# Scan gates in a new order, five gather buffers for the second weight, and another order of loads and sums ahead of the up projection

### What does this kernel compute?

```python
# layer 0; x is (8, 4096, 1024) float32
def attn(x):
    h = layernorm(x)                          # with gains and biases
    v = h @ Wv + bv
    log_f, log_i = log_sigmoid(h @ Wf + bf), log_sigmoid(h @ Wi + bi)
    o = sigmoid(h @ Wo + bo)
    F = cumsum(log_f)
    scores = exp(log_i[j] + F[i] - F[j])      # causal, j <= i
    scores = scores / (scores.sum(-1) + 1e-6)
    x = x + o * (scores @ v)
    m = layernorm(x) @ W1 + b1                # 1024 x 3072
    m = square(where(m > 0, m, 0.01 * m))
    return x + m @ W2 + b2
def compose(logits, A, B):                    # top 32 of 256, rank 64
    vals, idx = top_k(logits, 32)
    return einsum('k,kir,kro->io', softmax(vals), A[idx], B[idx])
x = x + layernorm(attn(layernorm(x)))
W1c, W2c = compose(fc1...), compose(fc2...)   # 1024 x 4096, 4096 x 1024
x = x + layernorm(gelu(layernorm(x) @ W1c) @ W2c)
```

### What does the change do?

Scan: in tiles k = 0, 4, 8, ... the denominator matmuls stand behind the state product, no longer ahead of num. The second broadcast (gate_bc with 1) stands behind proj_o. VectorE and ScalarE do their second half of the gates (gates4 with 1) in the following tile, VectorE behind the update of ab, ScalarE behind the tanh; VectorE takes the denominator only after the product with the output gate.

Second weight: blk2 has five buffers instead of three. The two new ones lie where both buffers of xt1, xt2 and xt4 come later, so sum_x(0, ...) and the transposing loads of the first x block move behind the last gather and into the last step. load_w1 and sum_w1 stand earlier. quad6 of the first group waits for two sums instead of three, and quad7 for the third.

```diff
@@ -188,7 +188,7 @@
 
 
     resw2 = arena("resw2", 16 * D, BF16, 0)
-    blk2 = [arena(f"blkb{p}", 4096, BF16, 32 + 8 * p) for p in range(3)]
+    blk2 = [arena(f"blkb{p}", 4096, BF16, (32, 40, 48, 72, 80)[p]) for p in range(5)]
     stg2 = [arena(f"stgb{p}", 2048, F32, (120, 136, 144, 128, 152)[p]) for p in range(5)]
     tb1, tb2, tb4 = (arena(f"tb{p}", 4096, BF16, (120, 128, 112)[p]) for p in range(3))
     cr, cu, cw = ([arena(f"c{n}{p}", 512, F32, 88 + 4 * i + 2 * p) for p in range(2)] for i, n in enumerate("ruw"))
@@ -292,7 +292,7 @@
     s_x1s = [sem(f"s_x1s{p}") for p in range(2)]
     s_xns = [sem(f"s_xns{p}") for p in range(2)]
     s_stg2 = [sem(f"s_stgb{p}") for p in range(5)]
-    s_blk2 = [sem(f"s_blkb{p}") for p in range(3)]
+    s_blk2 = [sem(f"s_blkb{p}") for p in range(5)]
     s_r2 = sem("s_r2")
     s_p1, s_p2, s_p3, s_p4, s_p5, s_p6, s_p7 = (Later(s_x[p], 16 * len(range(p, NT, XR))) for p in range(7))
     s_cr, s_cu, s_cw, s_c11 = (Later(s_stg[p], 16 * 4) for p in range(4))
@@ -473,12 +473,12 @@
             for p in range(2):
                 e.wait_ge(s_x1s[p], 16 * 16)
                 e.wait_ge(s_xns[p], 16 * 16)
-            for q in range(4, 8):
+            for q in range(6, 10):
                 e.wait_ge(*s_p4.at(q))
-                load_xT(0, q - 4)
-            for q in range(8, 12):
-                e.wait_ge(*s_p4.at(q))
-                load_w1((q - 8) // 2, q % 2)
+                load_w1((q - 6) // 2, q % 2)
+            e.wait_ge(s_blk2[0], 32 * 4)
+            for n in range(4):
+                load_xT(0, n)
             e.wait_ge(*s_p3.at(16))
             for h in range(2):
                 load_w1(2, h)
@@ -555,9 +555,9 @@
 
             def gather_a2(q):
                 for i in range(2):
-                    e.indirect_dma_start(blk2[q % 3][:, i * 2048:(i + 1) * 2048], None, a2t_d,
+                    e.indirect_dma_start(blk2[q % 5][:, i * 2048:(i + 1) * 2048], None, a2t_d,
                                          bass.IndirectOffsetOnAxis(idxh[:, 0:1], 0),
-                                         element_offset=(q * 2048 + i) * 2048).then_inc(s_blk2[q % 3], 16)
+                                         element_offset=(q * 2048 + i) * 2048).then_inc(s_blk2[q % 5], 16)
 
             def add_b2(u):
                 e.wait_ge(s_xr[u % 2], 16 * (u // 2 + 1))
@@ -649,13 +649,15 @@
                         gather_a2(1)
             e.wait_ge(s_f2, NT)
             gather_a2(2)
+            gather_a2(3)
             rstd1(mv4[0], s_var4, NT - 1, s_rs4)
-            for q in range(3, 16):
-                e.wait_ge(*s_p4.at(q - 2))
+            gather_a2(4)
+            for q in range(5, 16):
+                if q == 5:
+                    rstd1(mv3[1], s_var3, NT, s_rs3)
+                e.wait_ge(*s_p4.at(q - 4))
                 gather_a2(q)
-                if q == 3:
-                    rstd1(mv3[1], s_var3, NT, s_rs3)
-                if q == 5:
+                if q == 6:
                     rstd1(mv4[1], s_var4, NT, s_rs4)
             for n in range(NT):
                 u = n ^ 1
@@ -839,8 +841,6 @@
             e.wait_ge(s_bp, 2)
             for k in range(NT):
                 j = COMP0[k]
-                if k % 4 == 0:
-                    gate_den(k // 4)
                 num(k)
                 if j < COMP0[k + 1]:
                     compose(j)
@@ -849,17 +849,19 @@
                     gate_cols((k + 1) // 4)
                 if k + 1 < NT:
                     state(k)
+                    if k % 4 == 0:
+                        gate_den(k // 4)
                     if k % 4 == 3:
                         gate_bc((k + 1) // 4, 0)
                     proj_v(k + 1)
-                    if k % 4 == 3:
-                        gate_bc((k + 1) // 4, 1)
                 if j < COMP0[k + 1]:
                     compose(j)
                 if k % 4 == 2 and k + 2 < NT:
                     gate_z((k + 2) // 4)
                 if k + 1 < NT:
                     proj_o(k + 1)
+                    if k % 4 == 3:
+                        gate_bc((k + 1) // 4, 1)
             for j in range(NLOOP, 64):
                 compose(j)
 
@@ -921,7 +923,7 @@
                 mm.then_inc(*done.up())
 
             def raw(q, h, o):
-                return lambda k: blk2[q % 3][:, (8 * h + k) * 256 + o:(8 * h + k) * 256 + o + 128]
+                return lambda k: blk2[q % 5][:, (8 * h + k) * 256 + o:(8 * h + k) * 256 + o + 128]
 
             def cols(t):
                 return lambda k: t[:, k * 128:(k + 1) * 128]
@@ -931,7 +933,7 @@
                 return lambda c: t[:, o + c * 512:o + c * 512 + 128]
 
             def prod1(q):
-                e.wait_ge(s_blk2[q % 3], 32 * (q // 3 + 1))
+                e.wait_ge(s_blk2[q % 5], 32 * (q // 5 + 1))
                 if q < 2:
                     e.wait_ge(s_r2, 2)
                 if q >= 2:
@@ -1010,7 +1012,7 @@
                 J = quad(G, i)
                 e.wait_ge(*s_c21.at(J - 1))
                 if i == 0:
-                    e.wait_ge(*s_xs.at(4 * G + 3))
+                    e.wait_ge(*s_xs.at(4 * G + (3 if G else 2)))
                 if G == 0 and i % 4 == 0:
                     e.wait_ge(*s_ws1.at(i + 2))
                 prod(bY[J % 2], 512, wtile(5, i), xop(G)[5], True, s_p6)
@@ -1022,6 +1024,8 @@
 
             def quad7(G, i):
                 J = quad(G, i)
+                if G == 0 and i == 0:
+                    e.wait_ge(*s_xs.at(3))
                 if G == 0 and i % 4 == 0:
                     e.wait_ge(*s_ws1.at(i + 3))
                 e.wait_ge(*s_cu.at(J + 1))
@@ -1324,6 +1328,15 @@
                 if k >= 1:
                     v.wait_ge(s_S, k)
                 v.scalar_tensor_tensor(ab, stS, egc, psC, op0=ALU.mult, op1=ALU.add).then_inc(s_acc, 1)
+                if k % 4 == 0 and k:
+                    gates4(k // 4, 1)
+                if k % 4 == 3 and k + 1 < NT:
+                    gates2((k + 1) // 4)
+                if k + AHEAD < NT:
+                    stats(k + AHEAD)
+                v.wait_ge(s_th, k + 1)
+                v.wait_ge(s_acc, k + 1)
+                v.scalar_tensor_tensor(ab, ob, 1.0, ab, op0=ALU.add, op1=ALU.mult).then_inc(s_gt, 1)
                 if k % 4 == 0:
                     v.wait_ge(s_dnm, k // 4 + 1)
                     v.tensor_copy(dq[(k // 4) % 2], psE[:, 280:288]).then_inc(s_dnc, 1)
@@ -1335,13 +1348,6 @@
                 v.tensor_scalar(d[:, 1:2], d[:, 0:1], 2.0, 2e-6, op0=ALU.mult, op1=ALU.add).then_inc(*dv.up())
                 v.wait_ge(*dv.now())
                 v.reciprocal(d[:, 2:3], d[:, 1:2]).then_inc(s_rd, 1)
-                if k % 4 == 3 and k + 1 < NT:
-                    gates2((k + 1) // 4)
-                if k + AHEAD < NT:
-                    stats(k + AHEAD)
-                v.wait_ge(s_th, k + 1)
-                v.wait_ge(s_acc, k + 1)
-                v.scalar_tensor_tensor(ab, ob, 1.0, ab, op0=ALU.add, op1=ALU.mult).then_inc(s_gt, 1)
                 if k + 1 < NT:
                     v.wait_ge(s_sm, k + 1)
                     v.scalar_tensor_tensor(stS, stS, dec, psC, op0=ALU.mult, op1=ALU.add)
@@ -1356,8 +1362,6 @@
                 v.scalar_tensor_tensor(xs[k % XR], ab, d[:, 2:3], xs[k % XR], op0=ALU.mult, op1=ALU.add).then_inc(s_xb, 1)
                 if k + 1 < NT:
                     evac_v(k + 1)
-                if k % 4 == 3 and k + 1 < NT:
-                    gates4((k + 1) // 4, 1)
                 if k % 4 == 2 and k + 2 < NT:
                     gates1((k + 2) // 4)
 
@@ -1421,11 +1425,11 @@
 
             def sum_a2(q, h):
                 k3 = lambda t: t.rearrange("p (k m) -> p k m", k=8)
-                b = blk2[q % 3].rearrange("p (k m) -> p k m", k=16)
+                b = blk2[q % 5].rearrange("p (k m) -> p k m", k=16)
                 a11, a21, a12, a22 = b[:, 0:8, 0:128], b[:, 0:8, 128:256], b[:, 8:16, 0:128], b[:, 8:16, 128:256]
                 s1, s2, s4 = (k3(t) for t in sA[q % 2])
                 if h == 0:
-                    v.wait_ge(s_blk2[q % 3], 32 * (q // 3 + 1))
+                    v.wait_ge(s_blk2[q % 5], 32 * (q // 5 + 1))
                     if q >= 2:
                         v.wait_ge(*s_p6.at(q - 1))
                         v.wait_ge(*s_p5.at(q - 1))
@@ -1546,6 +1550,7 @@
                     v.wait_ge(*s_xs.at(4 * G + 1))
                     v.tensor_tensor(b12, b22, b12, op=ALU.subtract).then_inc(*s_xs.up())
                 if i == 2:
+                    v.wait_ge(*s_xs.at(4 * G + 1))
                     if G:
                         v.wait_ge(*s_p6.at(quad(G, 0)))
                     v.tensor_tensor(t2, b22, t1, op=ALU.subtract).then_inc(*s_xs.up())
@@ -1604,10 +1609,16 @@
                     sum_a2(0, 1)
                 if q + 1 < 16:
                     sum_a2(q + 1, 0)
+                else:
+                    sum_x(0, 0)
+                    sum_x(0, 2)
                 add_w(q)
                 add_22(q)
                 if q + 1 < 16:
```

(15 more changed lines are left out.)

### Where does the old version spend its time?

One profiled execution on the slowest core, in us unless ns is written; L12 is line 12 of the kernel. 1 busy time (PEld: TensorE's weight loads), 2 busy tenths in 40 slices (PEclk: granted clock), 3 DMA queues, 4 the chain that ended last, 5 costly groups with the idle time before them and its releaser, 6 DMA issues.

```text
span 2284.5 us, 32385 instructions; the slowest of 8 cores (2268.4 to 2284.5 us)
## 1 busy us (share of the span) xinstructions
PE 2186.1 (96%) x10292; PEld 992.9 (43%) x10292; DVE 1397.3 (61%) x2199; ACT 808.3 (35%) x1091; POOL 364.3 (16%) x443
## 2 busy tenths in 40 slices
PE   7799999999689999999999999999999999999997
PEld 3344444444234444444444444444444444444443
DVE  4657666665556566567566664666565676555564
ACT  4543333322444344345345311044444441111111
POOL 1222211211123223223313411000000000000000
PEclk8999999999799999999999999999999999999999
DMA  8676556556984434444434879573634554544543
GB/s 226 183 179 140 130 125 145 130 120 186 276 147 147 134 106 135 139 111 129 130 85 144 219 162 209 132 190 93 157 102 111 157 157 175 184 152 183 181 161 116
DMA packets 232248, 347.76 MB, mean 152 GB/s; under 512 B 103185, under 2 KB 168721, under 8 KB 225425
## 3 DMA queue, kind: packets, MB, share of 16 engines
q1 hardware_dynamic: 210482, 272.28, 40.2%
q0 software_dynamic: 14688, 56.63, 13.4%
q10 hardware_dynamic: 6912, 16.78, 1.9%
HBM read 252.85 MB, written 109.05 MB: 158 GB/s over the span
## 4 chain that ended last, share of the span: by engine, by line
PE 85%; DMA 6%; DVE 3%; issue 2%; ACT 1%; POOL 1%; SPq 0%; DVEq 0%; ACTq 0%; POOLq 0%
PE psA L919 8%; PE psC L919 8%; PE psD L744 7%; PE psA L899 7%; PE psC L882 7%; PE psB L899 6%; PE psC L1046 6%; PE psA L1046 6%; PE psB L669 5%; PE psA L669 4%; PE psD L919 3%; PE psE L919 3%; PE psD L882 3%; PE psE L882 3%; PE psE L1046 2%
## 5 line engine op out<-in xcount | busy, mean ns | idle before, releaser
L744 PE MATMUL psD<-blk,resw 128*128 128x512 bf16 x896 | 205.9, 384 | 3.9 <-issue 3.0
L528 POOL TENSOR_TENSOR mva<-mva,powc 128x1 f32<-128x1 f32 x64 | 46.5, 727 | 988.3 <-DVE mva L1161 988.3
L882 PE MATMUL psC<-h2T,w1a_b 128*128 128x512 bf16 x768 | 176.4, 383 | 21.6 <-DMA h2T<-h2row 21.6
L899 PE MATMUL psA<-w2a_b,mT 128*128 128x512 bf16 x768 | 172.0, 384 | 5.8 <-ACT mT L1845 3.8
L1451 DVE SCALAR_TENSOR_TENSOR prel<-prel 128x512 f32<-128x512 f32 x192 | 131.9, 707 | 62.0 <-ACT prel L1840 62.0
L899 PE MATMUL psB<-w2a_b,mT 128*128 128x512 bf16 x768 | 168.4, 379 | 0.0
L744 PEld LDWEIGHTS psD<-blk,resw 128*128 128x128 bf16 x896 | 88.4, 99 | 112.6 <-issue 9.2
L1920 ACT ACTIVATE pb<-pb,mva 128x1024 f32<-128x1024 f32 x32 | 39.7, 1241 | 261.5 <-POOL mva L530 261.5
L882 PEld LDWEIGHTS psC<-h2T,w1a_b 128*128 128x128 bf16 x768 | 75.6, 99 | 114.7 <-issue 27.4
L669 PE MATMUL psA<-wv_b,hT 128*128 128x512 bf16 x512 | 118.3, 385 | 4.5 <-ACT wv_b L1702 4.5
L899 PEld LDWEIGHTS psA<-w2a_b,mT 128*128 128x128 bf16 x768 | 75.5, 99 | 99.7 <-issue 11.2
(11 more groups left out here) (278 smaller groups left out, 3884.9 us busy)
## 6 DMA issues: line engine op xcount, KB each, us to landing
g_scr<-gst SPq DMA_DIRECT2D x64, 512.0 KB, 3.4
gT<-g_scr SPq DMA_DIRECT2D x16, 2048.0 KB, 7.7
xs<-x SPq DMA_DIRECT2D x32, 512.0 KB, 5.7
xb_scr<-xs SPq DMA_DIRECT2D x32, 512.0 KB, 5.7
xa<-xb_scr SPq DMA_DIRECT2D x32, 512.0 KB, 4.5
xr<-xb_scr SPq DMA_DIRECT2D x32, 512.0 KB, 3.5
xo<-x SPq DMA_DIRECT2D x32, 512.0 KB, 4.3
x_scr<-x SPq DMA_DIRECT2D x32, 512.0 KB, 5.1
```

What stands on the lines that cost most here:

```text
L528: e.tensor_tensor(m[:, 3:4], m[:, 2:3], powc[:, 0:1], op=ALU.pow).then_inc(*po.up())
L744: mm = e.matmul(cbank(j), resw[:, (i // 4) * 8192 + q * 512 + (i % 4) * 128:(i // 4) * 8192 + q * 512 + (i % 4 + 1) * 128], blk[n % 2][:, ...
L882: mm = e.matmul(fcb[j % 4], w1a_b[:, c * HA + fb * 128:c * HA + (fb + 1) * 128], h2T[g % 2][:, c * 512:(c + 1) * 512], start=(c == 0), sto ...
L899: mm = e.matmul(psAB[u % 2][:, n * 512:(n + 1) * 512], mT[:, fb * 512 + i * 128:fb * 512 + (i + 1) * 128], w2a_b[:, fb * 1024 + n * 512:fb ...
```

### What were the times without the change?

| | |
|---|---|
| median of the timed runs | 2309.21 us |
| the profiled execution's own time | 2286.06 us |
| its span, slowest core | 2284.5 us |
| spans of the eight cores | 2268.4 to 2284.5 us |
| mean granted TensorE clock, eight cores | 0.985 to 0.990 |
| TensorE busy | 2186.1 us (96%) |
| VectorE busy | 1397.3 us (61%) |
| ScalarE busy | 808.3 us (35%) |
| GpSimd busy | 364.3 us (16%) |
| scan, with the first composition | about 92 to 542 us |
| second weight's composition | about 1294 to 1490 us |

### What did the forecast say?

TensorE was taken to bound the kernel, busy 96% of the span where the change acts. Gains of 10.6 and 4 us less 2 us of new waits made about 13 us, 0.6%: 2296 us, range 2284 to 2308 us.

### Faster or slower?

Faster: a run takes 1.6% less time than it did.

| | before | after |
|---|---|---|
| median of the timed runs | 2307.93 us | 2271.06 us |
| the profiled execution's own time | 2286.06 us | 2268.83 us |
| spans of its eight cores | 2268.4 to 2284.5 us | 2253.0 to 2267.3 us |

The ratio is 0.9841, with a 95% interval of 0.9812 to 0.987: 36.9 us less, where 13 us were forecast and 2284 us was the lower bound. The two medians are over four executions each; the ratio, and every comparison behind it, leaves out executions in which some cores ran at a lower TensorE clock, one of the four in each row here. The profiled executions differ by only 17 us; that the timed ones differ by 37 us is the first thing to explain.

A forecast was written before the change was run, and what follows sets the result against it.

The forecast's parts named there:

- TensorE's idle time is all there is to win: Wherever the change acts, TensorE is busy 96% of the span, so only its little idle time can be won.
- 10.6 us of waits for the gates' second broadcasts: Scan: second gate broadcasts wait 10.6 us for VectorE in six waits; behind the output projection all of it is won.
- 4 of the 4.8 us that the denominators cost: Scan: denominator matmuls wait 3.1 us for ScalarE's gates, a slower clock adds 1.7 us; 4 us counted as won.
- 2 us of new waits: Scan: ScalarE reaches the second half of the gates later, half a microsecond of new waiting in some groups, 2 us lost.
- five buffers, earlier gathers and the later transposes give nothing around the second weight's composition: Second weight's composition: TensorE has almost nothing to give, one wait of 0.9 us before its first sum; gain nothing.
- five buffers only shift transfers: Second weight's gathers: five buffers and earlier gathers shift transfers, not the end; gain nothing.
- the transposes, now late, might hold up the first product of the up projection: First x block's loads behind the last gather: at twice the time TensorE stands about 35 us, 2335 us; held unlikely.

### Why was the prediction wrong?

The kernel became 36.9 us faster (2307.93 to 2271.06 us), where 13 us were forecast. The gain has two parts: shorter waits for the gates in the scan, and the four transposing loads of the first x block moved out of the stage in which blocks of the second weight are gathered. With the scan part alone the kernel took 2296.5 us against 2315.4 us of the kernel before on the same chip; with all but the scan part, 2291.0 us. These two differences, 19 and 24 us, are each uncertain by 25 to 27 us; that both parts are real shows in the traces. The forecast knew the first part only; the second is what it missed.

- That TensorE's idle time is all there is to win: right. Nothing that TensorE does became shorter: on the slowest core 10292 matmuls kept it busy for 2186.1 us before and 2182.4 us after.
- The scan, forecast as 10.6 us of waits for the gates' second broadcasts, 4 of the 4.8 us that the denominators cost, and 2 us of new waits against them, 12.6 us in all: right. On core 3 it is 15.9 us shorter, 13.4 us without a wait that varies anyway. The second broadcasts' 10.6 us went whole; of the denominators' 3.1 us 1.3 us are left; the new waits that I charged with 2 us hardly came, 0.9 us in five pieces on the slowest core after. The lower clock behind the denominators' wait went with it: before, the granted clock was 0.57 of 2.4 GHz in the first 2.8 us there and sixteen matmuls took 5.30 us, after, sixteen of the same shape took 3.61 us. 10.6, 3.5 and minus 0.9 are 13.2 us.
- That five buffers, earlier gathers and the later transposes give nothing around the second weight's composition: this step failed. It gave about 24 us: before, gathers came late beside the transposing loads, on some of the cores, and TensorE waited for them. The forecast was read from one core of one execution, in which TensorE waited 0.9 us there. Core 7 of the very same execution waited 9.5 us for gathered blocks, and its stage was 207.2 us long where core 3 had 191.0 us; core 7's span was 2284.4 us, within 0.1 us of the slowest, and its own waits would have told it. In the 20 executions of the kernel before that the experiments brought, the fastest core was near 2271 us in the median and the slowest near 2316 us, with 65 of 160 cores over 2295 us. The profiled one, at 2286 us, was an unusually quiet one, and the 23 us between it and the timed median of before as it stood then, 2309.21 us, was the hint that something strikes some cores and not others. With the change, none of 80 cores (10 executions) was over 2295 us.
- That five buffers only shift transfers: right in itself. With three buffers, and with the gathers as late as these allow, but everything else of the change, the kernel took 2270.9 us, with five 2272.5 us. I had put the move of the transposes under the same heading and looked at it only as a danger.
- That the transposes, now late, might hold up the first product of the up projection (priced at 35 us, and held unlikely): not so. Alone they were through in 10.4 to 14.0 us on the eight cores, by 1441 us with the last packet, in place of 24.5 to 49.8 us, and that product came at 1472.9 us on the slowest core. I had seen that no other gather would run beside them and drew from it that they would be in time, but not the other half, that the gathers would be rid of them.

What shows the transposes to be the cause: with them beside the gathers again, the two weight loads and their sums behind them as before, and all else of the change kept, the kernel took 2307.9 us, and they took 103.9 us on one core. TensorE there waited 40.4 us, not for gathers, which had five buffers, but for the stores of the finished weight. The kernel with the transposes behind the gathers, and the gathers no further ahead than before, took 2271.4 us on that chip. What the core's DMA engines did from 1340 to 1440 us, beside the same stage of the whole change on core 7, from 1340 to 1425 us (TensorE, its weight loads, VectorE, ScalarE and GpSimd busy, granted clock, DMA share, GB/s):

```profile
1340.00:1440.00 100.00, 64.09 (x266) 27.26 (x265) 27.16 (x42) 5.37 (x9) 9.47 (x10) 0.81 1.30 101
```

```profile
1340.00:1425.00 85.00, 85.00 (x396) 38.52 (x395) 44.90 (x67) 8.55 (x15) 13.51 (x15) 1.00 0.92 201
```

The DMA engines were taken nearly or wholly in both, but moved 101 GB/s with transposes among the transfers and 201 GB/s with plain weight loads in their place.

The packets tell more. The same four loads are 8192 packets of 256 bytes, nearly all that this queue carried. What SyncE's DMA queue took while they ran, on core 3 before (1360.8 to 1387.7 us), on core 7 before (1347.8 to 1397.5 us), on the core on which they took 103.9 us (1339.2 to 1443 us) and on core 7 after, behind the last gather (1427.7 to 1439.2 us), as packets, MB and share of the 16 DMA engines:

```profile
q1 hardware_dynamic: 7341, 1.86, 42.1%
```

```profile
q1 hardware_dynamic: 7094, 1.79, 77.5%
```

```profile
q1 hardware_dynamic: 7232, 1.83, 80.7%
```

```profile
q1 hardware_dynamic: 6739, 1.70, 93.8%
```

Share times 16 engines times the stretch, divided by the packets, gives about 25, 87, 185 and 26 ns for one. So beside gathers the packets were as quick on core 3 as alone, and only took turns; on the other two cores each took three to seven times as long. On core 7 before, from 1390 to 1400 us, 460 packets of this queue held the engines wholly (a share of 135%) for 0.12 MB, and 26 packets of the gathers came through, where it had been 375 from 1370 to 1380 us. The block gathered then came 5.35 us late. The Trainium skill says in "DMA: Bandwidth & Descriptors", section "Queues, rings and completion order", that each DMA engine takes turns between the queues that have work for it, packet by packet. By that rule slow packets of the transposes' queue hold up gathers and stores on other queues; the traces agree: gathers came late with three buffers, stores with five.

What stays open: why the packets of the same four transposes are quick on one core and slow on another in one execution (25 against 50 us for the four before, 29 against 104 us with five buffers). Nor did any run put back the transposes and leave the weight loads and their sums where the change has them; but TensorE had waited 35.9 of its 40.4 us before the first of those loads went out. It wasn't tried whether they would be as harmful beside stores alone, or beside gathers alone.

### What carries over to other kernels?

Read a stage on every core before calling it free: where the metric is the slowest of eight, a transfer that comes late now on one core and now on another is paid nearly every time, and one core's profile may not have it. A timed median well above the profiled execution, 2309 against 2286 us here, was a sign of that. When a transfer comes late, ask first what shares the DMA engines with it: issuing four transposing loads 55 to 80 us later was worth about 25 us, and two more buffers nothing that could be measured.

### What did the runs show of the hardware?

- Four transposing loads, 512 KB each, took 10.4 to 15.7 us beside little else, and 24.5 to 104 us beside gathers and stores, up to the last issue.
- Counted to the last packet, they took 27.0 to 39.4 us on 15 of the 24 cores that had them beside gathers (the kernel before, the one with the scan part alone, and the one with five buffers; eight cores each) at 24 to 36 ns per packet in the mean, and TensorE waited for no gather and no store there. On the other nine they took 53.2 to 107.7 us (47 to 170 ns per packet), and it waited on each of these. Behind the last gather it was 13.0 to 17.9 us and 21 to 27 ns on all 40 cores.
- A short wait costs more than itself. Behind the 5.35 us wait for a block on core 7 the granted clock was 0.50 of 2.4 GHz, that is 1.2 GHz, and eight matmuls took 3.57 us that take 1.89 us at full clock. Windows on core 7 before, the columns as above:

```profile
1400.00:1408.00 8.00, 8.00 (x38) 3.44 (x36) 1.60 (x3) 0.00 (x0) 1.89 (x2) 1.00 1.07 299
1413.40:1416.90 3.50, 3.50 (x9) 1.27 (x10) 3.22 (x6) 0.00 (x0) 0.00 (x0) 0.50 0.92 249
```

So 9.5 us of waiting, in three waits, made the stage 16 us longer; the matmuls behind the three waits took 6.4 us more than at full clock. The Trainium skill gives the same two levels, 1.2 and 2.4 GHz, in "TensorE: Matmul & The Clock Gate", section "Part 1: The HAM clock gate"; the rows agree.
